# Attention logits from two fp32r parts with two heads in halves of the array, tile-to-tile stacking and an unrolled pipeline

**Profile.** How to read it: one execution, slowest core, us unless ns; L and a number is a source line. 1 busy time by engine, 2 the same in 40 slices (tenths; PEclk the granted TensorE clock), 3 DMA queues, 4 the chain that set the end, 5 groups by cost and what they waited for, 6 DMA issues and landing times.

```text
span 572.6 us, 12564 instructions
## 1 busy us (share of the span) xinstructions
PE 448.5 (78%) x3684; PEld 321.6 (56%) x3684; DVE 373.9 (65%) x1003; ACT 318.0 (56%) x589; POOL 276.3 (48%) x389
## 2 busy tenths in 40 slices
PE   3535588989896989797979889898989598628960
PEld 2424355766574767475756666666766364527850
DVE  5204555878684888687868677776878384427961
ACT  2431466758483768396757666676666366512210
POOL 3541433646463556454646454656453234312774
PEclk9975979989796999799989897999899799967995
DMA  8589788879697969595969898989888603317321
GB/s 270 188 255 126 111 132 145 108 177 103 167 97 170 101 165 110 161 111 156 109 177 90 187 97 174 101 172 119 151 120 130 97 28 119 133 40 249 125 99 64
DMA packets 114768, 77.76 MB, mean 136 GB/s; under 512 B 12131, under 2 KB 111429, under 8 KB 114562
## 3 DMA queue, kind: packets, MB, share of 16 engines
q1 hardware_dynamic: 109426, 64.79, 67.3%
q0 software_dynamic: 4224, 12.08, 5.8%
q10 hardware_dynamic: 1088, 0.53, 0.3%
HBM read 47.56 MB, written 29.98 MB: 135 GB/s over the span
## 4 chain that ended last, share of the span: by engine, by line
DMA 33%; PE 22%; issue 11%; DVE 10%; POOL 9%; ACT 6%; SPq 6%; POOLq 1%; DVEq 0%; ACTq 0%
DMA negmax_d<-nmp 17%; PE bank L964 7%; DMA c_sb<-in_ctx 6%; PE bank L955 5%; PE bank L1010 3%; PE bank L1021 3%; PE bank L979 3%; POOL nmp L470 2%; ACT probs L639 2%; DMA split_d<-parts 2%; DVE g_y L935 2%; DMA qs<-in_L_ffn_W 2%; POOL nmp L473 2%; DMA out<-ks,g_tok 2%; DMA qs<-negmax_d 2%
## 5 line engine op out<-in xcount | busy, mean ns | idle before, releaser
L776 DVE TENSOR_REDUCE mx<-bank 128x2 f32<-128x512 f32 x256 | 169.2, 685 | 96.0 <-PE bank L1021 93.6
L639 ACT ACTIVATE probs<-bank,mbias 128x512 f32<-128x512 f32 x256 | 166.2, 690 | 73.0 <-PE bank L1010 72.3
L1010 PE MATMUL bank<-qs,ks 102*128 102x256 bf16 x512 | 104.9, 289 | 42.7 <-DMA qs<-negmax_d 41.0
L1021 PE MATMUL bank<-ks,qs 99*128 99x256 bf16 x512 | 105.2, 291 | 13.9 <-DMA qs<-split_d 12.1
L979 PE MATMUL bank<-probs,v_sb 128*32 128x256 f32 x1024 | 87.6, 416 | 0.5 <-ACT probs L639 0.3
L1010 PEld LDWEIGHTS bank<-qs,ks 102*128 102x128 bf16 x512 | 44.0, 102 | 74.5 <-DMA qs<-negmax_d 32.3
L1021 PEld LDWEIGHTS bank<-ks,qs 99*128 99x128 bf16 x512 | 48.8, 103 | 35.6 <-issue 17.6
L596 ACT ACTIVATE qk<-bank,bias_qk 128x256 f32<-128x256 f32 x64 | 27.0, 473 | 46.1 <-PE bank L964 46.1
L555 POOL DMA_INDIRECT slots_d<-rows,sloti x32 | 33.3, 1040 | 31.3 <-DVE sloti L828 24.5
L486 POOL TENSOR_TENSOR qk<-qk,parts 128x512 f32<-128x512 f32 x32 | 37.1, 1159 | 15.3 <-ACT parts L605 15.3
L492 POOL TENSOR_TENSOR parts<-qk,parts 128x512 bf16<-128x512 f32 x32 | 37.1, 1160 | 15.2 <-ACT parts L610 15.2
(11 more groups left out here) (113 smaller groups left out, 785.1 us busy)
## 6 DMA issues: line engine op xcount, KB each, us to landing
split_d<-parts SPq DMA_DIRECT2D x32, 384.0 KB, 4.5
ks<-split_d SPq DMA_DIRECT2D x96, 128.0 KB
qs<-split_d SPq DMA_DIRECT2D x96, 128.0 KB
slots_d<-weT POOLq DMA_DIRECT2D x8, 520.0 KB, 6.8
g_rows<-slots_d SPq DMA_DIRECT2D x8, 520.0 KB, 5.3
x_sb<-in_x SPq DMA_DIRECT2D x16, 256.0 KB, 2.9
c_sb<-in_ctx SPq DMA_DIRECT2D x16, 256.0 KB, 3.1
xr<-in_x SPq DMA_DIRECT2D x16, 256.0 KB, 3.9
```

The source lines that it names most:

```text
L639: a.activation(probs[:, n % 4], P2[n % 2][:, :], ACT.Exp, bias=mbias[:, slot, (n // 2) % 2:(n // 2) % 2 + 1], scale=SCALE).then_inc(exp_do ...
L776: v.tensor_reduce(mx[:, h], P1[h % 2][:, :].rearrange("p (q t) -> p q t", q=TC), AX.X, ALU.max).then_inc(max_done, 1)
L1010: r = t_.matmul(P2[n % 2][:, j * S:(j + 1) * S], ks[0:KROWS, slot, h, c * P:(c + 1) * P], qs[0:KROWS, slot, h, :], start=True, stop=True)
L1021: r = t_.matmul(P1[h % 2][:, q * S:(q + 1) * S], qs[0:XROW, s, h, q * P:(q + 1) * P], ks[0:XROW, s, h, :], start=True, stop=True)
```

**Timings so far.**

- time of the runs, median: 577.01 us
- span of the profiled execution: 572.6 us
- PE busy: 448.5 us (78%)
- PEld busy: 321.6 us (56%)
- DVE busy: 373.9 us (65%)
- ACT busy: 318.0 us (56%)
- POOL busy: 276.3 us (48%)
- DMA: packets, moved, share of 16 engines in the main queue: 114768, 77.76 MB, 67.3%

**Computes.**

```python
q, k, v = split_heads(layernorm(x) @ Wq + bq), split_heads(c @ Wk + bk), split_heads(c @ Wv + bv)
attn = softmax(q @ k.T / 4 + mask * -1e9)          # 16 heads, 256 x 256
x = x + merge_heads(attn @ v) @ Wo + bo
n = layernorm(x)
p = softmax(n @ wg)                                # 8 experts, top 1
# a token's place is its count among the earlier tokens of its expert; places from 512 on are dropped
x = x + gate * (n[token] @ W[expert].T + b[expert])
```

**Modification.** q and k are split into two fp32r parts, with three products of parts, so a head's stack has 52 rows. Even and odd heads lie in partitions 0 to 63 and 64 to 127, and the two kinds of logits that alternate in TensorE's order use opposite halves. Stacking is one step of transfers from tile to tile, and so is the maximum's way into the stack: it is no longer negated but meets a row of -1, and it is split before its transposition. The projections are single f32 matmuls. The context, the experts' weights and the order of heads in the weights are laid out on the host, and the transposition of the context leaves the kernel. The projections of q and k move from i+3 to i+2, and the last step of the routing to i-2. The loop is written out, the mask is added through the stack alone, and in the last part ScalarE instead of VectorE normalises the slots and all gathers are issued ahead.

```diff
-PAIRS = [(0, 0), (0, 1), (1, 0), (0, 2), (2, 0), (1, 1)]
+PAIRS = [(0, 0), (0, 1), (1, 0)]
...
-        parts = sb("parts", [P, 2, 3, KC, S], BF16)
-        qs = sb("qs", [P, RING, H, S], BF16)
-        ks = sb("ks", [P, RING, H, S], BF16)
...
+        parts = sb("parts", [P, 2, 2, KC, S], F32R)
+        qs = sb("qs", [P, RING, HL, S], F32R)
+        ks = sb("ks", [P, RING, HL, S], F32R)
...
+        def _(sp):
...
+            def stack(side, b):
+                s = b % RING
+                tile = (qs, ks)[side]
+                sp.wait_ge(part_ready[side], b + 1)
+                for n in range(len(PAIRS)):
+                    for t in range(2):
+                        sp.dma_start(tile[t * HALF + n * DEP:t * HALF + (n + 1) * DEP, s].bitcast(F32),
+                                     parts[:, side, PART[side][n], t].bitcast(F32)).then_inc(stack_landed[side][s], 16)
+
+            def negmax(half, b):
+                s = b % RING
+                sp.wait_ge(took["MTb" if half else "MTa"], b + 1)
+                for t in range(2):
+                    sp.dma_start(qs[t * HALF + NROW:t * HALF + KROWS, s, 4 * half:4 * half + 4].bitcast(F32),
+                                 nmT[8 * t:8 * t + 8, half].bitcast(F32)).then_inc(nm_landed[half][s], 16)
...
+        def _(pool):
...
+            def max_parts(half, b):
+                c = mx_split[half]
+                pool.wait_ge(max_done, H * b + HL * (half + 1))
+                wait(pool, made["MTb" if half else "MTa"], b)
+                g.tensor_copy(mxs[:, half, :, :, 0], mx[:, half]).then_inc(c, 1)
+                pool.wait_ge(c, 2 * b + 1)
+                g.tensor_tensor(mxs[:, half, :, :, 1], mx[:, half], mxs[:, half, :, :, 0].bitcast(F32), ALU.subtract
+                                ).then_inc(c, 1)
+
+            def split(task, b):
+                side = SIDE[task]
+                pool.wait_ge(took[task], b + 1)
+                if b:
+                    pool.wait_ge(stack_landed[side][(b - 1) % RING], 16 * 2 * len(PAIRS) * rnd(b - 1))
+                g.tensor_copy(parts[:, side, 0], qk[:, side]).then_inc(part_high[side], 1)
+                pool.wait_ge(part_high[side], b + 1)
+                g.tensor_tensor(parts[:, side, 1], qk[:, side], parts[:, side, 0].bitcast(F32), ALU.subtract
+                                ).then_inc(part_ready[side], 1)
...
+            def normed(q):
+                e, r = q // 2, q % 2
+                if r == 0:
+                    act.wait_ge(g_landed[e], 16)
+                wait(act, gT_made, q - 1)
+                for j in range(2):
+                    t = 2 * r + j
+                    o = a.activation(g_n[:, q % 2, j], g_rows[:, e, t, 0:D], ACT.Identity,
+                                     bias=g_rows[:, e, t, NB:NB + 1], scale=g_rows[:, e, t, RSTD:RSTD + 1])
...
+            def product(task, i, lhs, rhs):
+                claim(pe, task, i)
+                o = bank_of(task)
+                for n in range(2):
+                    for c in range(KC):
+                        r = t_.matmul(o[:, n * S:(n + 1) * S], lhs(c, n), rhs(c, n), start=(c == 0), stop=(c == KC - 1))
+                r.then_inc(made[task], 1)
...
+            for i in range(FIRST, LAST + 1):
...
+                for s in range(H):
+                    t, h = s % 2, s // 2
+                    kt, qt = t * HALF, (1 - t) * HALF
...
+                    for u in range(2):
+                        if has(i):
+                            r = t_.matmul(P2[s % 2][:, u * S:(u + 1) * S], ks[kt:kt + KROWS, i % RING, h, u * P:(u + 1) * P],
+                                          qs[kt:kt + KROWS, i % RING, h, :], start=True, stop=True)
+                            if u:
+                                r.then_inc(p2_ready, 1)
+                        if has(i + 1):
+                            r = t_.matmul(P1[s % 2][:, u * S:(u + 1) * S], qs[qt:qt + NROW, (i + 1) % RING, h, u * P:(u + 1) * P],
+                                          ks[qt:qt + NROW, (i + 1) % RING, h, :], start=True, stop=True)
...
+                    if s == 0 and has(i):
+                        max_rows(1, i, i)
...
+                    if s == 8 and has(i + 1):
+                        max_rows(0, i + 1, i)
...
+def _laid_out(name, a):
...
+    if name in ("ctx_1024", "L0_ffn_W"):
+        return a.transpose(0, 2, 1)
```

More of the change, by code:

```diff
@@ L35 @@
 RING = 3
+XRING = 6
 EPS = 1e-5
@@ L260, in g_bank, with has @@
[L260 to L266, removed]
+        y_took = sem("y_took")
+        y_ready = sem("y_ready")
+        WK, WQ, WV, WO = range(4)
+        SIDE = {"Q": 0, "K": 1}
+        PART = [[q for q, _ in PAIRS], [k for _, k in PAIRS]]
+        FIRST, LAST = -3, B + 1
+        ROUND = [len(range(s, B, RING)) for s in range(RING)]
         def bank_of(task):
             return M[BANK[task]]
-        def has(stage, i, known):
-            return True if known is None else 0 <= known + stage < B
+        def has(b):
+            return 0 <= b < B
@@ L275, in wait, with rnd, claim @@
         def wait(eng, s, value):
[L277 to L286, removed]
+            if value > 0:
+                eng.wait_ge(s, value)
+        def rnd(b, ring=RING):
+            return b // ring + 1
+        def claim(pe, task, i):
             order = [t for t in TASKS if BANK[t] == BANK[task]]
-            n = order.index(task)
-            back = 0
-            while True:
+            n, turn = order.index(task), i
+            while turn >= FIRST:
@@ L292, in claim @@
                 n -= 1
                 if n < 0:
-                    n, back = len(order) - 1, back + 1
-                if known is not None and known - back < -3:
+                    n, turn = len(order) - 1, turn - 1
+                b = turn + BATCH[order[n]]
+                if has(b):
+                    pe.wait_ge(took[order[n]], b + 1)
                     return
[L297 to L304, removed]
@@ L428, in _ @@
-            looped(sp, turn)
-            for s in range(RING):
-                n = len(range(s, B, RING))
-                sp.wait_ge(scat_out[s], 32 * (n + 1))
-            sp.wait_ge(took["O"], B)
+                sp.dma_start(cT[:, b], c_v[b]).then_inc(c_landed[b], 16)
+            sp.wait_ge(row_set, 2)
+            for t in range(2):
+                for tile, at, row in ((qs, MROW, ones_row), (ks, NROW, minus_row)):
+                    dst = tile[t * HALF + at:t * HALF + at + 2].rearrange("p s h t -> p (s h) t")
+                    sp.dma_start(dst.bitcast(F32), row[:, :].bitcast(F32).rearrange("p (o t) -> p o t", o=1)
+                                 .to_broadcast([2, RING * HL, S])).then_inc(const_out, 16)
@@ L488, in low_part @@
-            def low_part(task, b):
-                side = 1 if task == "K" else 0
-                pool.wait_ge(mid_done[task], b + 1)
-                apart(pool)
-                g.tensor_tensor(parts[:, side, 2], qk[:, side], parts[:, side, 1], ALU.subtract).then_inc(split_done, 1)
-            def turn(i, known, slot, rnd):
-                if has(0, i, known):
-                    negmax_parts(1, i)
-                if has(3, i, known):
-                    pool.wait_ge(ln1_chain, 4 * (i + 4))
-                    apart(pool)
+            g.memset(far[:, :], FAR).then_inc(pool_const, 1)
@@ new lines, in _ @@
+            far_v = slots_d.rearrange("(n p r) c -> n p (r c)", p=P, r=FARR)
+            for i in range(FIRST, LAST + 1):
+                if has(i):
+                    max_parts(1, i)
+                if i == -1:
+                    pool.wait_ge(pool_const, 9)
+                    for n in range(FARS):
+                        g.dma_start(far_v[n], far[:, :]).then_inc(far_out, 16)
+                if i == 2:
+                    pool.wait_ge(far_out, 16 * FARS)
+                if has(i - 2):
+                    finish(i - 2)
+                if has(i + 2):
+                    split("Q", i + 2)
+                    split("K", i + 2)
+                if has(i + 1):
+                    max_parts(0, i + 1)
+                if has(i):
+                    s = i % XRING
+                    pool.wait_ge(xn_ready, i + 1)
+                    pool.wait_ge(bias_ready, 3)
+                    g.tensor_tensor(x_sb[:, s], x_sb[:, s], bo_sb[:, :].rearrange("p (o n) -> p o n", o=1).to_broadcast([P, TC, D]),
+                                    ALU.add).then_inc(xb_ready, 1)
+                if has(i - 1):
+                    b = i - 1
+                    s = b % RING
+                    pool.wait_ge(ln2_chain, 4 * (b + 1))
+                    g.tensor_scalar(rs2[:, 0], mv2[:, :, 1], EPS, None, ALU.add).then_inc(rs2_chain, 1)
+                    g.tensor_scalar(rs2[:, 1], mv2[:, :, 0], -1.0, None, ALU.mult).then_inc(rs2_chain, 1)
+                    pool.wait_ge(rs2_chain, 4 * b + 2)
+                    g.tensor_tensor(rows[:, s, :, RSTD], rs2[:, 0], expo[:, :], ALU.pow).then_inc(rs2_chain, 1)
+                    pool.wait_ge(rs2_chain, 4 * b + 3)
```

(134 more changed lines are left out.)

1027 lines of the change are left out of this document (329 added, 698 removed).

**Predicted.** A loop of latencies over a nearly full TensorE was taken to set the 26.2 us turn; at 20.5 us, VectorE limiting, sixteen turns save 91 us, the fill 20, the last part 12: 577 - 123 = 454 us, range 415 to 500.

**Outcome.** New time over old: 1.026, so slower.

The changed kernel takes 599.53 us, the median of four runs (589.73 to 601.07), against 577.66 us on the same chip; the ratio is 1.026 (1.016 to 1.036). The ratio is of the fast runs alone: by it the kernel is slower by 15 us, by the medians of all runs by 22 us, where 123 us of gain were forecast. The profile is of a run of 598.55 us. From its page: the span, TensorE, and three of the costliest groups (line, engine, operation, tiles, shapes, count, then busy us, mean ns of one, and the idle time before with what ended it).

A forecast was written before the change was run, and what follows sets the result against it.

The forecast's parts named there:

- Two heads side by side should bring the logits from 12.4 us a turn to 5 to 9, so TensorE falls to 16 to 19 us: TensorE's logits: 64 fp32r multiplies at 0.14 us, at worst unshared, take 5 to 9 us a turn instead of 12.4.
- The f32 projections are about a wash, 7 against 6.6 us a turn: TensorE's projections: sixteen f32 multiplies cost about 7 us, against 48 at 0.14 us, 6.6 us.
- The loop of latencies through the maxima and the context sets the turn; the change cuts it: Mid-run turn of 26.2 us: maxima through device memory, 5.10 us, and the context load, 2.92 us, set it; both shorten.
- VectorE becomes the limit at 18 us: VectorE in each turn: loses about 3 us of work and becomes the limit at some 18 us, plus 2.5 for stalls.
- Fill and last part give 32 us: Start and end of the run: the shorter fill gives some 20 us, the last part, 64 us long, gives 12.
- The way to a slower kernel: TensorE's logits: halves not side by side, 64 multiplies at 0.26 us, turns of 30 us, about 610 us; slower 0.05.

**Why the prediction was wrong.**

The forecast was 454 us, 123 us of gain, and the kernel became 15 to 22 us slower (599.5 us). The main cause of the measured outcome: the turn is bound by TensorE, whose work the change leaves at about 22 us a turn at the full clock, and whose clock is halved for longer than before, 118 instead of 63 us of 388. Filling the gap at the turn's end with useless multiplies brought 12 to 17 us back (582.1 us, mean clock over six turns 0.97 instead of 0.85), most of the loss; putting the projections back into three fp32r passes brought 22 to 26 us (573.0 us), and making the parts bf16 31 to 36 us (563.6 us), each more than the loss. The last two price TensorE's work, at less precision than the change has.

- **"Two heads side by side should bring the logits from 12.4 us a turn to 5 to 9, so TensorE falls to 16 to 19 us."** This step failed, at its start value. The 12.4 us added the busy times of two groups whose records overlap. From start to start at the full clock, the 64 bf16 multiplies of a turn held TensorE for 7.6 us, and from a union of 23.3 us only that could be subtracted. The end value was right: 6.2 us. So 1.4 us were gained and not 3.4 to 7.4. That the halves work is shown by putting both kinds in the same half, 678.3 us. The type took part of their gain: in a step of two fp32r pairs the second pair starts 0.22 us after the first, with bf16 parts 0.12 us, and the logits then took 4.9 us a turn.
- **"The f32 projections are about a wash, 7 against 6.6 us a turn."** Mis-sized. From start to start at the full clock they took 7.7 us a turn against 6.1 before, and these 1.6 us ate the gain of the logits. In records it is 37.4 / 4 = 9.4 us against 26.6 / 4 = 6.7 us, since the product for q falls into the stretch at the half clock. With three fp32r passes in their place the kernel was 22 to 26 us faster.
- **The clock was left out.** The turn that the forecast was read from, 26.2 us long, stood at the full clock throughout; six in a row before the change had 0.93 and 27.54 us a turn, after it 0.85 and 28.99 us. Busy time times the missing clock rose from 1.9 to 4.0 us a turn, which is more than the turn's growth of 1.45 us. At the end of a turn TensorE idles for VectorE's top-1, and the next 6 to 10 us run at 1.2 GHz. The gap filled, the time at the half clock went from 118 to 34 us in 388 us.
- **"The loop of latencies through the maxima and the context sets the turn; the change cuts it."** Right in mechanism. Both transfers left the chain of waits, where the maxima's had 20.3%. But the loop stood over a TensorE that had nearly as much to do as the turn is long, so cutting it uncovered TensorE at once: PE lines head the chain after.
- **"VectorE becomes the limit at 18 us."** Its work fell even to 99.57 / 6 = 16.6 us a turn, but it waited for TensorE. It came back into the chain with bf16 parts, the maxima with 11.5% of it.
- **"Fill and last part give 32 us."** The first logits came 6 to 9 us earlier (by query at 39.8 instead of 48.9 us, by key at 63.7 instead of 69.7), but the first scatter, now a turn later in the order, at 122.9 against 122.4 us; from the last scatter to the end it took 61.6 against 62.5 us. No run took this apart.
- **The way to a slower kernel** pointed at the logits on TensorE and at about 610 us, by halves that don't run side by side and 0.26 us a multiply, a price for which no row stood. They do run side by side, and a multiply under way took 0.12 us even in the same half; that the time came near 610 us is chance.

What stays open: why the second fp32r pair of a step waits longer than a bf16 pair. (A weight load took 0.18 to 0.19 us with fp32r parts and the second load started 0.11 us after the first; with bf16 it was 0.09 to 0.10 us and 0.02 us. That points at the loads, but no run took load and multiply apart.) Open, too, are why with the gap filled the clock still fell in every second turn, what the same filling would bring the kernel before, which had 63 us at the half clock itself, and how much of the time follows if all three causes are removed at once, beyond the 551.4 us of the gap filled and bf16 parts together.

**What to carry to other kernels.**

Before pricing a saving on TensorE, take the pace from the starts of successive matmuls: the records' durations overlap, and sums of them count work twice. Take it at a place whose granted clock has been read. Price a short group of matmuls from its first start to the start of what follows it, since its first and last multiply can cost more than those between. And when a wait is cut over an engine that is nearly full, look at what that engine still has to do, and whether a short gap in its order will cost its clock.

**What the runs showed of the hardware.**

- At the full clock, fp32r multiplies of 256 columns that were under way started 0.12 us apart, over 128 rows (kernel before) as over 50 to 52 rows of the same half; the second started 0.19 to 0.23 us after the first. In opposite halves the two of a pair started 0.01 us apart or less, and pairs under way 0.12 us apart.
- A step of four such multiplies, standing alone, took 0.67 us in the same half and 0.43 us in opposite halves, with bf16 parts in opposite halves 0.32 us.
- After a gap with 0.45 us of records in 2 us, TensorE was granted half its clock for 6 to 10 us; useless multiplies in the gap, behind 0.66 us of idle time, kept it full in one turn, cut the fall to some 3 us in the next, and made the kernel 12 to 17 us faster.
- Issuing one tile-to-tile transfer held its queue for 0.6 us, so twelve of them, 7.2 us, became a link of the limit as soon as the split ahead of them came later.
